# A four-layer graph network, one core: matrix turns moved from TensorE to DMA transposes of f16 halves, and layer 1's second product in split f16

### Which function is being tuned?

```python
h = relu(layernorm(x));  x = x + L0(h, adj)             # layer 1
h = relu(layernorm(x));  x = x + L1(h, nodemask, adj)   # layer 2
h = relu(layernorm(x));  x = x + L2(h, adj)             # layer 3
h = relu(layernorm(x));  x = x + L3(h, adj)             # layer 4

def hypergraph_conv(x, adj, W, b):
    H = (adj != 0);  w = adj[:, 0, :]
    m = (1 / H.sum(axis=1)) * (H^T @ (x @ W.T))
    return (1 / (H @ w)) * (H @ m) + b
def L0(x, adj):
    h = relu(hypergraph_conv(x, adj, W1, b1))            # 256 -> 512
    h = (h - mean(h)) * rsqrt(var(h) + 1e-5) * gamma + beta
    return hypergraph_conv(h, adj, W2, b2) + x           # 512 -> 256
def L1(x, mask, adj):                                    # 8 heads of 64
    q, k, v = heads(x @ W_qkv)
    attn = 0.33 * softmax(masked(q @ k.T / 8)) + 0.33 * masked(adj) + 0.33 * masked(exp(-adj))
    return (attn @ v) @ W_out + b_out
def L2(x, adj):
    s = (x @ w) @ a
    A = exp(leaky(8 * tanh((s_i + s_j) / 8), 0.1)) * adj
    return (A / A.sum(-1) * adj.sum(-1)) @ x @ w
def L3(x, adj):
    return relu(concat(x, adj @ x / adj.sum(-1)) @ W.T)
```

### What does the change do?

- `ht`, the turned incidence matrix `htm`, is made by four DMA transposes straight out of `hmat`; TensorE's turn and ScalarE's copy are gone.
- Layer 1's normalised rows are scaled by 256 in the norm's own scale, ScalarE writes one f16 high half (128 x 2048), GpSimd the low half in four pieces, and two DMA transposes turn them. Gamma is multiplied into W2 beforehand, beta times W2 is a row added by one more product, and W2 is split into f16 halves: each tile of `z` is 12 f16 products and that one, where it was 4 f32 products.
- The columns of layers 2, 3 and 4 (`h1t`, `h2t`, `h3t`) are made likewise: one f16 high half (128 x 1024) by ScalarE, one low half by GpSimd, one DMA transpose for each; the columns are laid out by node tile first.
- `h0` writes its f32 rows by four activations and its f16 half by one copy, instead of eight activations.
- Layer norms 1 to 4 have one more small GpSimd operation; the ones column of `yz` is written again for every batch.
- All task lists are ordered anew; SyncE's has eight more entries per part. The strings for the three kinds of part are alike; one is shown.

```diff
...
-          + tiles("gt", HD) + tiles("z", NT) + tiles("m2", NT) + tiles("x1", NT, "ln2_stats")
-          + [("ln2",), ("h1",)] + tiles("h1t", FD)
+          + [("glow",), ("gturn",)] + tiles("z", NT) + tiles("m2", NT) + tiles("x1", NT, "ln2_stats")
+          + [("ln2",), ("h1",), ("h1_low",), ("h1t",)]
...
-    "B": ("B", tiles("wo", NT, "lnb2_stats") + [("lnb2",), ("h2",)]
-          + tiles("h2t", FD) + tiles("y", NT) + [("sb",)] + tiles("leaky", NT) + tiles("pair_exp", NT)
-          + tiles("o2", NT, "lnb3_stats") + [("lnb3",), ("h3",)] + tiles("h3t", FD) + tiles("zp", NT)
+    "B": ("B", tiles("wo", NT, "lnb2_stats") + [("lnb2",), ("h2",), ("h2_low",), ("h2t",)]
+          + tiles("y", NT) + [("sb",)] + tiles("leaky", NT) + tiles("pair_exp", NT)
+          + tiles("o2", NT, "lnb3_stats") + [("lnb3",), ("h3",), ("h3_low",), ("h3t",)] + tiles("zp", NT)
...
-        "sp": ("JJJJXTXTTTTTTTTTTTTTTTOOBOO"),
-        "pool": ("KWKKKGFWFBWWBBWBBFWBWWFOOFOO"),
-        "act": ("VVVEEQHEEVQJHQJJEEHEEJFEFGEFHHFFEQEZHQFEEQHFFFBZZZFBBEEHFEEBBBBHBFBEEBHEFBFFBEHEEFHF"
-                "FFFEEHEEHFFBFFBEFEBHFFEFEBHBBBFOFOFOFFO"),
-        "dve": ("VMMVIMMIVQMMLVIQMMQMKIBMKFIKLFBFBMBMBKBFBLIMBMQBFIMQMFQFFFFFFNLIMMFIBMBMFBMBBBIMLIMF"
-                "BBBMBFFFFFIFFFMNMBLBBBBIBMMIBBBMLMFFMMFIFIBNFBFFLFFFFFFFFFFNBFBBFBBBBBFF"),
-        "pe": ("VVSVSQSVQJSQJBSJKKJKSFFBPFFBKBFQPSZQQSFPPFSFFZZZFBBSFPSBBBBBSFPPSFFFPBBBPSBFPFFFSPFF"
-                "FSFBPFBFPFFBBFFFFBBPPBPFBBFBFF"),
+        "sp": ("JJJXJXTTFFFFTTTTBTTTTTFTBTTTTFOOBOO"),
+        "pool": ("WKKKGKFWFBWBWBWBFBBFWBBWWFFFOOOO"),
+        "act": ("VVVEEQHEEQHQJVJEJEGEHJEEEHHFEEZHQEQFEFHFFBQZEZEHFEZFEBHBBBEBEFBBHFFFBEEHBFEEEEHHBEFE"
+                "FFFEEHFFFFHEEBHBBBFOOOFFO"),
+        "dve": ("VMMIVMMVIQLMQMMQMVMMIFKBIKIFFLBKMBBMKBILBMMIBBBFMQFQFFFFFMFFIMNMQLIMMFFMIBBBBMLFIBBB"
+                "FFFFFFFFBMMMLMMMIIBNBBBBBBBBMIMLMIMFFFFFFFIFLFFFFFFFFFNBBNBBBBBBFF"),
+        "pe": ("VVSVSQQSJJQSVSBJKKJBKSBKBZFPSQQPSPFFFFPZSQZZSFFSBBBBBPFFFFPSPPSBSBBBPSPPSFFFFPFFFFBF"
+                "FFFBBBPPBBPPBBFF"),
...
+            def ht(b, t):
+
+                sp.wait_ge(hmat_done, b.nth(1, 1))
+                sp.sem_inc(sp_went, 1)
+                if b.before().exists():
+                    sp.wait_ge(ready["x1"], b.before().nth(4, 4))
+                    sp.sem_inc(sp_went, 1)
+                sp.dma_start_transpose(htm[:, :, t * P:(t + 1) * P], hmat[:, t, :]).then_inc(hturned, 16)
+
+            def gturn(b):
+
+                sp.wait_ge(ghigh_done, b.nth(1, 1))
+                sp.sem_inc(sp_went, 1)
+                sp.wait_ge(xh_done, b.nth(2, 2))
+                sp.sem_inc(sp_went, 1)
+                sp.dma_start_transpose(gturned_[0].rearrange("p t h n -> p (t h) n"), gpiece[0]).then_inc(gturned, 16)
+                sp.wait_ge(glow_done, b.nth(4, 4))
+                sp.sem_inc(sp_went, 1)
+                sp.dma_start_transpose(gturned_[1].rearrange("p t h n -> p (t h) n"), gpiece[1]).then_inc(gturned, 16)
+
+            def columns(high, low, to, source, turned_):
+
+                def turn_columns(b):
+                    sp.wait_ge(high, b.nth(1, 1))
+                    sp.sem_inc(sp_went, 1)
+                    sp.dma_start_transpose(to[:, 0].rearrange("p t f n -> p (t f) n"), source[:, 0]).then_inc(turned_, 16)
+                    sp.wait_ge(low, b.nth(1, 1))
+                    sp.sem_inc(sp_went, 1)
+                    sp.dma_start_transpose(to[:, 1].rearrange("p t f n -> p (t f) n"), source[:, 1]).then_inc(turned_, 16)
+                return turn_columns
...
+            def ln_upscales(name, chain):
+
+                def scales(b):
+                    pool.wait_ge(ln_moments[name], b.nth(4, 4))
+                    pool.tensor_tensor(vpe[:, chain], moments[:, chain, :, 1], eps_tile[:],
+                                       ALU.add).then_inc(ln_scale[name], 1)
+                    pool.tensor_tensor(mneg[:, chain], moments[:, chain, :, 0], minus_upscale[:],
+                                       ALU.mult).then_inc(ln_scale[name], 1)
+                    pool.wait_ge(ln_scale[name], b.nth(5, 1))
+                    pool.tensor_tensor(rroot[:, chain], vpe[:, chain], half_power[:],
+                                       ALU.pow).then_inc(ln_scale[name], 1)
+                    pool.wait_ge(ln_scale[name], b.nth(5, 3))
+                    pool.tensor_tensor(rstd[:, chain], rroot[:, chain], upscale[:],
+                                       ALU.mult).then_inc(ln_scale[name], 1)
+                    pool.tensor_tensor(nmr[:, chain], mneg[:, chain], rroot[:, chain],
+                                       ALU.mult).then_inc(ln_scale[name], 1)
+                return scales
...
-                pool.wait_ge(h0_done, b.nth(8, 8))
+                pool.wait_ge(h0_done, b.nth(5, 5))
...
+            def g_low(b):
+
+                pool.wait_ge(ghigh_done, b.nth(1, 1))
+                for t in range(NT):
+                    half = slice(t * DH, (t + 1) * DH)
+                    pool.tensor_tensor(gpiece[1][:, half], rbuf[:, t, :], gpiece[0][:, half], ALU.subtract)\
+                        .then_inc(glow_done, 1)
+
+            def low_columns(high, source, piece, done):
+
+                def low_half(b):
+                    pool.wait_ge(high, b.nth(1, 1))
+                    pool.tensor_tensor(piece[:, 1], source[:].rearrange("p t d -> p (t d)"), piece[:, 0], ALU.subtract)\
+                        .then_inc(done, 1)
+                return low_half
...
+                if t == 0:
+                    pool.wait_ge(h2turned, b.nth(32, 32))
+                    pool.memset(yz[:, :, D:D + 1], 1.0).then_inc(ones_done, 1)
...
-            def ht(b, t):
-                act.wait_ge(ready["ht"], b.nth(4, t + 1))
-                act.activation(htm[:, t, :], bank_of(b, "ht", t).bitcast(F16)[:, 0:NODES], ACT.Copy)\
-                    .then_inc(by_act["ht"], 1)
-
             def h0(b):
                 act.wait_ge(ln_scale["ln0"], b.nth(4, 4))
                 act.wait_ge(x_in, b.nth(16, 16))
+                if b.before().exists():
+                    act.wait_ge(h1_low, b.before().nth(1, 1))
                 for t in range(NT):
-
-                    for target in (hrow[:, t, :], hz[:, t, 0:D]):
-                        act.activation(target, xs[:, b.index % 3, t, :], ACT.Relu, bias=nmr[:, 0, t:t + 1],
-                                       scale=rstd[:, 0, t:t + 1]).then_inc(h0_done, 1)
+                    act.activation(hrow[:, t, :], xs[:, b.index % 3, t, :], ACT.Relu, bias=nmr[:, 0, t:t + 1],
+                                   scale=rstd[:, 0, t:t + 1]).then_inc(h0_done, 1)
+                act.wait_ge(h0_done, b.nth(5, 4))
+                act.activation(hz[:, :, 0:D], hrow[:], ACT.Copy).then_inc(h0_done, 1)
...
-                act.wait_ge(ln_scale["ln1"], b.nth(4, 4))
+                act.wait_ge(ln_scale["ln1"], b.nth(5, 5))
                 for t in range(NT):
                     act.activation(rbuf[:, t, :], rbuf[:, t, :], ACT.Identity, bias=nmr[:, 0, t:t + 1],
                                    scale=rstd[:, 0, t:t + 1]).then_inc(g1_done, 1)
-
-            def gt(b, h):
-
-                act.wait_ge(ready["gt"], b.nth(4, h + 1))
-                act.activation(rbuf[:, :, h * P:(h + 1) * P],
-                               bank_of(b, "gt", h).rearrange("p (t n) -> p t n", t=NT), ACT.Identity,
-                               bias=bcol[:, h:h + 1], scale=gcol[:, h:h + 1]).then_inc(by_act["gt"], 1)
+                act.wait_ge(g1_done, b.nth(4, 4))
+                act.activation(gpiece[0], rbuf[:].rearrange("p t n -> p (t n)"), ACT.Copy).then_inc(ghigh_done, 1)
             def z(b, t):
                 act.wait_ge(ready["z"], b.nth(4, t + 1))
-                act.activation(hz[:, t, 0:D], bank_of(b, "z", t)[:, 0:D], ACT.Copy).then_inc(by_act["z"], 1)
+                act.activation(hz[:, t, 0:D], bank_of(b, "z", t)[:, 0:D], ACT.Copy, scale=wback[:, 7:8]).then_inc(by_act["z"], 1)
...
-                act.wait_ge(ln_scale["ln2"], b.nth(4, 4))
+                act.wait_ge(ln_scale["ln2"], b.nth(5, 5))
                 for t in range(NT):
                     act.activation(hrow[:, t, :], xs[:, b.index % 3, t, :], ACT.Relu, bias=nmr[:, 0, t:t + 1],
                                    scale=rstd[:, 0, t:t + 1]).then_inc(h1_done, 1)
-
-            def h1t(b, f):
-                act.wait_ge(ready["h1t"], b.nth(2, f + 1))
-                act.activation(cols[:, 0, f, :], bank_of(b, "h1t", f), ACT.Copy, scale=COL_SCALE)\
-                    .then_inc(by_act["h1t"], 1)
+                act.wait_ge(h1_done, b.nth(4, 4))
+                act.activation(hpiece[:, 0], hrow[:].rearrange("p t d -> p (t d)"), ACT.Copy).then_inc(h1_high, 1)
...
+                act.wait_ge(h2_done, b.nth(4, 4))
+                act.activation(hbpiece[:, 0], hb[:].rearrange("p t d -> p (t d)"), ACT.Copy).then_inc(h2_high, 1)
...
-            def h2t(b, f):
```

(114 more changed lines are left out.)

181 lines of the change are left out of this document (107 added, 74 removed).

### Where does the old version spend its time?

How to read it: one execution, slowest core, us unless ns; L and a number is a source line. 1 busy time by engine, 2 the same in 40 slices (tenths; PEclk the granted TensorE clock), 3 DMA queues, 4 the chain that set the end, 5 groups by cost and what they waited for, 6 DMA issues and landing times.

```text
span 2035.2 us, 46614 instructions
## 1 busy us (share of the span) xinstructions
PE 1862.0 (91%) x16542; PEld 1280.1 (63%) x16542; DVE 1471.9 (72%) x3724; ACT 1555.0 (76%) x3049; POOL 803.9 (40%) x733
## 2 busy tenths in 40 slices
PE   2377799999999999999999999999999999999766
PEld 2244567666666767666666767666666767666554
DVE  2547587887868687887868787787868787786722
ACT  1447698897979698797979788797979788797732
POOL 0113343534435343543535343443535343444321
PEclk8688899999999999999999999999999999999987
DMA  4016464656565565656565475656565475655630
GB/s 123 1 33 104 91 129 84 142 94 137 90 139 92 90 139 86 141 91 137 93 119 108 86 142 93 137 94 137 91 121 107 85 144 95 137 95 105 115 73 11
DMA packets 671988, 210.07 MB, mean 103 GB/s; under 512 B 634640, under 2 KB 654736, under 8 KB 671760
## 3 DMA queue, kind: packets, MB, share of 16 engines
q1 hardware_dynamic: 671760, 207.09, 52.9%
HBM read 47.62 MB, written 8.39 MB: 28 GB/s over the span
## 4 chain that ended last, share of the span: by engine, by line
PE 72%; DVE 12%; ACT 7%; issue 6%; POOL 1%; SPq 1%; DMA 1%; DVEq 0%; ACTq 0%; POOLq 0%
PE bank L1134 21%; PE psS L1254 7%; PE bank L1190 6%; PE psO L1272 6%; PE bank L1281 5%; PE bank L1334 5%; PE bank L1290 4%; PE bank L1208 3%; PE bank L1168 3%; ACT rows L710 2%; PE bank L1218 2%; DVE nbias L971 2%; DVE pieces L978 2%; PE bank L1159 2%; PE bank L1298 2%
## 5 line engine op out<-in xcount | busy, mean ns | idle before, releaser
L547 POOL TENSOR_TENSOR pieces<-rows,pieces 128x1024 f16<-128x1024 f32 x128 | 273.1, 2134 | 408.0 <-ACT pieces L723 407.9
L710 ACT ACTIVATE rows<-rows,nbias,escale 128x512 f32<-128x512 f32 x512 | 411.1, 805 | 15.1 <-DVE nbias L971 15.1
L964 DVE CUSTOM_DVE_ANT_0 rows<-psS,mbias 128x512 f32<-128x512 f32 x512 | 341.9, 685 | 61.7 <-PE psS L1254 34.1
L723 ACT ACTIVATE pieces<-rows 128x1024 f16<-128x1024 f32 x256 | 267.8, 1053 | 2.7
L1272 PEld LDWEIGHTS psO<-vs,pt 128*128 128x128 f16 x6144 | 208.9, 99 | 42.8 <-issue 19.1
L1272 PE MATMUL psO<-vs,pt 128*128 128x64 f16 x6144 | 217.6, 194 | 5.7 <-DVE orow L991 4.1
L1254 PE MATMUL psS<-qk 64*128 64x512 f16 x1536 | 211.3, 381 | 10.0 <-DVE smax L964 10.0
L1134 PE MATMUL bank<-cols,wqks 128*128 128x512 f16 x768 | 187.3, 388 | 3.2 <-DVE cols L949 3.2
L541 POOL TENSOR_TENSOR th<-th,adjb 128x512 f32<-128x512 f32 x64 | 91.6, 1441 | 223.6 <-ACT th L740 223.6
L978 DVE TENSOR_TENSOR pieces<-rows,pieces 128x1024 f16<-128x1024 f32 x128 | 156.1, 1219 | 17.4 <-ACT pieces L723 17.4
L565 POOL TENSOR_TENSOR th<-th,adjb 128x512 f32<-128x512 f32 x64 | 86.9, 1361 | 126.3 <-ACT th L774 126.3
(11 more groups left out here) (183 smaller groups left out, 4133.7 us busy)
## 6 DMA issues: line engine op xcount, KB each, us to landing
rbuf<-in_adj_dram SPq DMA_DIRECT2D x16, 1024.0 KB, 6.3
adjb<-in_adj_dram SPq DMA_DIRECT2D x64, 256.0 KB, 3.6
xs<-in_x_dram SPq DMA_DIRECT2D x16, 512.0 KB, 4.7
pt<-pieces SPq DMA_TRANSPOSE x512, 3.2
out_dram<-hb SPq DMA_DIRECT2D x16, 512.0 KB, 3.2
th<-in_L_gnn_W_dram SPq DMA_DIRECT2D x2, 512.0 KB, 5.3
adjb<-in_L_gnn_W_qkv_dram SPq DMA_DIRECT2D x4, 256.0 KB, 6.7
mrow<-in_nodemask_dram SPq DMA_DIRECT2D x16, 64.0 KB, 7.1
```

The lines of the kernel that those rows point to most:

```text
L547: pool.tensor_tensor(pieces[:, n % PIECE_SLOTS, 1], rows[:, n % ROW_SLOTS], pieces[:, n % PIECE_SLOTS, 0], ALU.subtract).then_inc(low_done ...
L710: act.activation(rows[:, slot, e, :], rows[:, slot, e, :], ACT.Exp, bias=nbias[:, slot, e:e + 1], scale=escale[:, b.slot, t:t + 1], accum_ ...
L723: act.activation(pieces[:, n % PIECE_SLOTS, 0], rows[:, n % ROW_SLOTS], ACT.Copy).then_inc(high_done, 1)
L964: dve.tensor_tensor_reduce(rows[:, slot, e, :], psS[b.nth(2 * PAIR_TILES, g) % 3][:], mbias[:, b.slot], 1.0, -3.4e38, ALU.add, ALU.max, sm ...
```

### How long did it take before?

| | before |
|---|---|
| median of the timed runs | 2030.4 us (2025.99 to 2030.63) |
| profiled execution, its own time | 2036.9 us |
| span of the profile | 2035.2 us |
| TensorE products busy | 1862.0 us, 91% |
| ScalarE busy | 1555.0 us, 76% |
| VectorE busy | 1471.9 us, 72% |
| GpSimd busy | 803.9 us, 40% |
| mean granted TensorE clock | 0.966 |
| DMA queue q1, share of 16 engines | 52.9%, 207.09 MB |
| chain that ended last | PE 72%, DVE 12%, ACT 7%, issue 6% |

### What was predicted before the run?

The prediction took TensorE as the main bound (busy 91%, 72% of the chain). TensorE's 50 us plus 15 us from VectorE and ScalarE gave about 65 us gain, with 5 us taken off for waits: 1970 us, between 1905 and 2040.

### Did it help?

Change in run time: +3.4%.

The changed kernel is slower: 2099.8 us in the median (2093.49 to 2104.48, 4 runs) against 2030.4 us, a ratio of 1.0345 with a 95% interval of 1.0313 to 1.0377.

A forecast was written before the change was run, and what follows sets the result against it.

The forecast's parts named there:

- strongest way to the other side: SyncE's in-order queue holds score turns behind a column turn awaiting GpSimd's low half: about 2080 us; slower had chance 0.22.
- TensorE has 50 us less to do: TensorE: turns removed, less layer 1's dearer second product, net 3.1 us a batch, 50 us in 16 batches.
- ScalarE has 68 us less, VectorE 56 us less, 15 us of it gain: Copies and low halves go; both engines hold 19% of the chain, lose about 4% of their work: 15 us gain.
- The work of the two other batches fills most of the 8 us by which layer 1's rows come later, so 5 us off the gain: Layer 1's rows wait some 8 us longer; other batches' work should fill most, so 5 us off the gain.
- SyncE's in-order queue holds the score turns, and 8 us are lost in each part: SyncE: score turns wait behind a column turn; 8 us per part eats more than the gain, about 2080 us; slower 0.22.

### Why was the prediction wrong?

The prediction was 1970 us (1905 to 2040), faster with a chance of 0.70; the kernel takes 2099.8 us against 2030.4 us. Its strongest way to the other side named the right quarter, a time of 2080 us from a hold-up at GpSimd's low half, but saw it in SyncE's queue only.

**The main cause.** To turn an operand on TensorE took one short pass. To turn it by DMA takes a copy on ScalarE, a subtraction on GpSimd and two transfers, and in the fixed lists of these engines each of these stands ahead of the attention scores' work, which TensorE needs to go on. So in each middle part of the pipeline (one batch in each of its three stages) TensorE stands still for 8.1 us, 1.7 us before, and works at 1.2 GHz for 5.8 us, 0.5 us before. That loses 6.4 and 2.6 us, against 6.2 us of work saved. Two pieces of the loss were isolated by kernels that leave work out. They stand on a variant of the changed kernel in which VectorE takes three of the scores' maxima earlier and ScalarE one high half; at 1.036 of the kernel before it is as slow as the changed kernel, at 1.0345. With the f16 halves of layer 1's rows cut to a sixteenth it took 1.0076; with the new transposes left out instead, 1.0113; with both, 0.9927, or 2020.5 us. In the time of the kernel before, 1% being 20.3 us, the halves of layer 1's rows cost 58 us, the transfers 50 us, both together 88 us. The change as a whole lost 69 us: what it saved was less than what these two cost. What the halves cost includes what GpSimd's subtraction does to VectorE beside it (below); that was not separated.

**"TensorE has 50 us less to do": the way was right, the size too low.** The sum took layer 1's second product as 16 f32 products of 0.219 us a batch, 3.5 us, and so as dearer by 2.2 us in f16. But the trace has two records of 0.219 us for each f32 product, so it took 7.0 us, and the f16 form, 1.43 us for each of four tiles, is 1.3 us cheaper. With the 5.3 us of turns that go, 6.6 us a batch is the sum, not 3.1; measured are 6.2 us of work at the full clock in a part, some 100 us in 16. TensorE's busy time fell by 68.7 us only, as it counts products at 1.2 GHz at their length. So the step erred to the careful side, and what the waits took is larger than the 69 us by which the kernel became slower. Where TensorE is held up less, the saving shows: with the new transposes left out, five parts had no time at the half clock and took 110.8 to 113.8 us, where the kernel before takes 114.9 us.

**"ScalarE has 68 us less, VectorE 56 us less, 15 us of it gain": the sizes were half right, the use of them wrong.** ScalarE lost 61.5 us of work. VectorE lost only 24.5 us; two of its operations became slower (below) and took 41.7 us more together. But a share of the chain can't be scaled with an engine's total: ScalarE's share rose from 7% to 16% while its work fell. What counts is whether the pieces on the way to the next score became shorter, and the new ones lie on that way.

**"The work of the two other batches fills most of the 8 us by which layer 1's rows come later, so 5 us off the gain": this step failed.** The wait was sized too low and its filling was assumed: 5 us is 0.3 us a batch, and TensorE's standstills grew by 6.4 us in a part. With the task lists of the kernel before, the second product of layer 1 stood still for 12.4 us a batch, and the kernel took 2365.8 us (1.1648). The new lists fill most of that wait with other work (1.5 us a batch is left), and it comes back at another place. A batch has 16 score tiles, and three row buffers serve them in turn. In the trace with the maxima early, layer 1's rows hold ScalarE for 1.91 us and GpSimd for 4.50 us; score 11's low half waits behind them on GpSimd, its row buffer stays taken, VectorE can't write the maximum of score 14, and TensorE stands still for 4.59 us ahead of score 15. Cutting only the low half of the rows brought this to 2.8 us and the time to 2073.1 us (1.0194); cutting the high half as well, to 1.2 us and 2051.2 us (1.0076). An engine that is busy for 48% of the time held up one that is busy for 86%, because of its place in a list.

**"SyncE's in-order queue holds the score turns, and 8 us are lost in each part", the way to a slower kernel: a part of it, not the whole.** The score turns were held, 615 us in all between being ready and being issued where it was 173 us, but TensorE's own wait for them rose from 1.6 to 11.6 us only. Leaving out every new transpose, and so the hold-up and the waits for transfers alike, brought 2045.4 us, 54 us less, and still 0.74% above the kernel before; that is 2.5 us in a middle part, not 8. That its 2080 us came near the 2099.8 us is luck to that extent. Of the 51.7 us between the profiled spans 32.8 lie in the 13 middle parts, 18.9 us in the filling and emptying of the pipeline, where fewer batches are under way. How much of it is the list, and how much the landing of the transfers themselves, was not separated.

**The clock was left out of the prediction.** In the kernel after, neighbouring parts with the same work took 113 us at a granted clock of 1.00 and 120 us at 0.97. Behind a standstill of 2.40 us the clock fell to 1.2 GHz for most of the next 4.5 us, and a tile of layer 3's product took 3.56 us, where 1.83 us is its time at 2.4 GHz. In the nine of 13 middle parts with such a drop the next standstill was 3.4 to 3.5 us, in the four without it 1.9 us. What the drops cost in all was not measured by itself; by half of their time it is an estimate of 2.6 us in a part more than before.

**Moving tasks did not mend it.** Putting VectorE's maxima ahead of a layer norm's statistics removed a standstill of 2.4 us, and the next one grew from 3.4 to 4.6 us; the time was 2089.1 us (1.027), then 2102.9 us (1.036) with a second place mended. So the place of the maxima in VectorE's list, at which TensorE's idle time is booked, was not the cause by itself: in the changed kernel GpSimd's hold-up of the row buffer ends only 1.56 us before VectorE comes to the maximum, so it sets the end once the maximum is moved. What remains open is the difference between the 2020.5 us without both pieces and the 1970 us that were forecast; a standstill of 3.3 us ahead of the next product is left there, behind the new high half of layer 4's rows by ScalarE's list; leaving that out was not tried. The variant without both pieces also still has 3.4 us of the half clock in a part.

### What carries over to other kernels?

Work moved off the busiest engine pays only if the new way is short enough for the place where its result is wanted, and if none of its pieces stands in a list ahead of something that this engine needs: follow the new pieces through each engine's order and through the buffers that they keep occupied, not through busy shares. The wait that a profile books is the last link; ask what that one waited for, until a piece of the change comes up, and cut that piece to see. And count a standstill of TensorE with the slower clock that can follow it. Before sizing a product from its records, count how many records one product has.

### What did the runs show of the hardware?

- TensorE's granted clock went down to 1.2 GHz for 3.4 us at a time behind standstills of 2.3 us and more in most parts of the kernel after, but not in all: one part at the full clock throughout has standstills of 2.3 and 1.9 us as well. In the kernel before, two of 13 parts had such a drop behind the 1.7 us standstill that all 13 have.
- An f32 product of 256 columns took two records of 0.219 us, an f16 one a single record of 0.109 us: four f32 products cost 1.75 us, and twelve f16 products 1.31 us.
- VectorE became slower beside GpSimd. Its product of two columns in SBUF, 128 x 1, took 186 ns in the mean before and 537 ns after; it is the same instruction, but GpSimd now makes low halves at that time:

```profile
L1039 DVE TENSOR_TENSOR rden<-rden,deg 128x1 f32<-128x1 f32 x64 | 11.9, 186 | 2.2
```

```profile
L1144 DVE TENSOR_TENSOR rden<-rden,deg 128x1 f32<-128x1 f32 x64 | 34.3, 537 | 2.2
```

  It took 307 ns with the maxima early, and 190 ns there with layer 1's halves cut to a sixteenth. The low halves of the scores on VectorE went from 1219 to 1371 ns; with the halves cut they still take 1328 ns, and why is open. The Trainium skill, "SBUF — State Buffer", section "SBUF: two separate sides", says that VectorE and GpSimd share one pair of ports as an exclusive lock, which a VectorE instruction with two SBUF inputs needs as well, and that the loser waits for the whole instruction. The trace agrees: this operation has two SBUF inputs, and its mean falls from 307 to 197 ns when GpSimd's subtraction alone is cut.
